# First expert stage: rolled steps on TensorE and ScalarE, first products of 512 columns, a stacked low-rank product, hinted region loops

### Which function is being tuned?

```python
cap = int(T * CAP_FACTOR / E)              # 320
for k in range(K):
    ...
    h = gelu(jnp.einsum('ecd,edf->ecf', buf, w1) + b1[:, None, :])
    y = jnp.einsum('ecf,efd->ecd', h, w2) + b2[:, None, :]
    a = jnp.einsum('ecr,erd->ecd', gelu(jnp.einsum('ecd,edr->ecr', buf, wd)), wu)
    y = y + a
    ...
sh = gelu(xt @ sw1 + sb1) @ sw2 + sb2
sh = sh + gelu(xt @ swd) @ swu
out = out + 0.2 * sh
```

### What does the change do?

- TensorE: steps 2 to 13 of a region become a loop of three rounds with four steps each; steps 1 and 14 to 16 stay unrolled. ScalarE: the 16 steps become a loop of two rounds, except in region 0. The inner loops carry no hint.
- The first product is made in one piece of 512 columns where four tiles are used, and in two halves of 320 where five are. The banks of `hb` no longer rotate: the first piece always goes to bank 0, the second to bank 1. A first product waits for gelu of the step before.
- The low-rank product: the high, low and raw parts of the activations are stacked on partitions, with two rows of ones, against stacked weights with the bias, so each tile takes one matmul instead of three. VectorE makes one more copy for it. The host lays the weights out in 98 rows.
- The region loops of every engine are opened with a hint for the back edge.
- The row count of an expert is read before the low-rank branch instead of after it.

```diff
--- before.py
+++ after.py
@@ -1250,9 +1250,10 @@
         g_raw = sb("g_raw", [P, 2, REGION])
         gh, gl = sb("g_hi", [P, 2, REGION], F32R), sb("g_lo", [P, 2, REGION], F32R)
         a_raw = sb("branch_g_raw", [RANK, REGION])
-        ah, al = sb("branch_g_hi", [P, REGION], F32R), sb("branch_g_lo", [P, REGION], F32R)
-        wub_raw = sb("wu_b2_raw", [RANK + 1, D])
-        wubh, wubl = sb("wu_b2_hi", [P, D], F32R), sb("wu_b2_lo", [P, D], F32R)
+        a_stack = sb("branch_g_stack", [P, REGION], F32R)
+        wub_raw, wub = sb("wu_b2_raw", [3 * RANK + 2, D]), sb("wu_b2_stack", [P, D], F32R)
         wd_raw = sb("wd_raw", [P, E + 1, KC * RANK])
         wdh, wdl = sb("wd_hi", [P, KC, RANK], F32R), sb("wd_lo", [P, KC, RANK], F32R)
         b1 = sb("b1_sb", [P, (E + 1) * FC])
@@ -1280,28 +1281,41 @@
+            def regions(first, last):
+                return nc.Fori(first, last, engines=[eng.engine], hint_back_edge=True)
             body(0, 0, 4, (0, 4))
-            with eng.Fori(1, B - 1) as v:
+            with regions(1, B - 1) as v:
                 body(v, 0, 4, (0, 4))
             body(B - 1, 0, 4, (1, 5))
-            with eng.Fori(B, B + E - 1) as v:
+            with regions(B, B + E - 1) as v:
                 body(v, v - (B - 1), 5, (v - (B - 2), 5))
             body(B + E - 1, E, 5, None)
-        def half_of(tiles, half):
+        def halves(tiles):
+            if tiles == 4:
+                return [(S, slice(0, S))]
             n = tiles * P // 2
-            return n, slice(half * n, (half + 1) * n)
-        def by_filling(eng, v, tiles, steps):
+            return [(n, slice(0, n)), (n, slice(n, 2 * n))]
+        def by_filling(eng, v, tiles):
             if tiles == 4:
-                return steps(4)
+                return lambda steps: steps(4)
             filled = eng.value_load(routing.filled[0:1, bass.ds(v - B, 1)], min_val=0, max_val=REGION)
-            with eng.If(filled > 4 * P):
-                steps(5)
-            with eng.Else():
-                steps(4)
+            def choose(steps):
+                with eng.If(filled > 4 * P):
+                    steps(5)
+                with eng.Else():
+                    steps(4)
+            return choose
+        def splits_of_g(v, a):
+            return (STEPS + 1) * v + (a + 2 if not isinstance(a, int) or a >= 0 else 0)
         def order(tiles):
@@ -1367,9 +1381,8 @@
                     before = splits(v, tiles)
                     if c == 0:
                         pe.wait_ge(x_loaded, 16 * v + 16)
-                        if not first:
-                            pe.wait_ge(gelu_done, 2 * STEPS * v - 2)
                     elif c in (None, 1):
                         if not first:
                             pe.wait_ge(gelu_done, 2 * STEPS * v)
                     else:
@@ -1381,70 +1394,81 @@
                         mm.then_inc(xt5_full, 1)
                     else:
                         for t in range(4):
-                            mm = pe.transpose(hb[:, 1 + c % 2, t * P:(t + 1) * P],
+                            mm = pe.transpose(hb[:, 2 - c % 2, t * P:(t + 1) * P],
                                               x_raw[:, t, c * P:(c + 1) * P], k.ident[:, :])
                         mm.then_inc(xt_full, 1)
                 def body(v, w, tiles, after):
-                    def hidden(a, used):
-                        width = RANK if a == 0 else P
-                        if a == 0:
+                    def multiply(out, wh, wl, rows):
+                        for c in range(KC):
+                            pe.matmul(out, wh[:, c, :], xh[:, c, rows], start=(c == 0), stop=False)
+                            pe.matmul(out, wh[:, c, :], xl[:, c, rows], start=False, stop=False)
+                            mm = pe.matmul(out, wl[:, c, :], xh[:, c, rows], start=False, stop=(c == KC - 1))
+                        return mm
+                    def hidden(a, parity, used):
+                        width = RANK if parity is None else P
+                        if parity is None:
                             pe.wait_ge(xt_split, splits(v, tiles) + tiles)
                             pe.wait_ge(branch_split, 2 * v + 2)
                             wh, wl = wdh, wdl
                         else:
                             pe.wait_ge(w1_split, FC * v + a)
-                            wh, wl = w1h[:, (a - 1) % 2, :, :], w1l[:, (a - 1) % 2, :, :]
-                        for half in range(2):
-                            n, rows = half_of(used, half)
-                            pe.wait_ge(gelu_done, 2 * STEPS * v + max(2 * a + half - 2, 0))
-                            out = hb[0:width, (2 * a + half) % 3, 0:n]
-                            for c in range(KC):
-                                pe.matmul(out, wh[:, c, :], xh[:, c, rows], start=(c == 0), stop=False)
-                                pe.matmul(out, wh[:, c, :], xl[:, c, rows], start=False, stop=False)
-                                mm = pe.matmul(out, wl[:, c, :], xh[:, c, rows], start=False, stop=(c == KC - 1))
-                            mm.then_inc(h_full, 1)
-                    def output(a, used, turns={}):
-                        if a == 0:
+                            wh, wl = w1h[:, 1 - parity, :, :], w1l[:, 1 - parity, :, :]
+                        parts = halves(used)
+                        for i, (n, rows) in enumerate(parts):
+                            if parity is not None:
+                                pe.wait_ge(gelu_done, 2 * (STEPS * v + a) + i + 1 - len(parts))
+                            mm = multiply(hb[0:width, i, 0:n], wh, wl, rows)
+                            mm.then_inc(h_full, 2 // len(parts))
+                    def output(a, parity, used, turns={}, last=False):
+                        if parity is None:
                             pe.wait_ge(y_taken, v)
-                            sh, sl, wh, wl = ah, al, wubh[:, :], wubl[:, :]
                         else:
                             pe.wait_ge(w2_split, FC * v + a)
-                            i = (a - 1) % 2
-                            sh, sl, wh, wl = gh[:, a % 2, :], gl[:, a % 2, :], w2h[:, i, :], w2l[:, i, :]
-                        pe.wait_ge(g_split, STEPS * v + a + 1)
-                        span = tiles if a == 0 else used
+                        pe.wait_ge(g_split, splits_of_g(v, a))
+                        span = tiles if parity is None else used
                         for t in range(span):
                             tile = slice(t * P, (t + 1) * P)
-                            pe.matmul(y[:, t, :], sh[:, tile], wh, start=(a == 0), stop=False)
-                            pe.matmul(y[:, t, :], sh[:, tile], wl, start=False, stop=False)
-                            mm = pe.matmul(y[:, t, :], sl[:, tile], wh, start=False,
-                                           stop=(a == STEPS - 1 or t >= used))
+                            if parity is None:
+                                mm = pe.matmul(y[:, t, :], a_stack[0:3 * RANK + 2, tile], wub[0:3 * RANK + 2, :],
+                                               start=True, stop=(t >= used))
+                            else:
+                                sh, sl = gh[:, parity, tile], gl[:, parity, tile]
+                                wh, wl = w2h[:, 1 - parity, :], w2l[:, 1 - parity, :]
+                                pe.matmul(y[:, t, :], sh, wh, start=False, stop=False)
+                                pe.matmul(y[:, t, :], sh, wl, start=False, stop=False)
+                                mm = pe.matmul(y[:, t, :], sl, wh, start=False, stop=last)
                             if t == span - 1:
                                 mm.then_inc(y_done, 1)
                             for c in turns.get(t, []):
                                 turn(v + 1, after[1], c)
                     def steps(used):
-                        for a in range(1, STEPS):
-                            hidden(a, used)
-                            if a < STEPS - 1 or not after:
-                                output(a - 1, used)
+                        hidden(1, 1, used)
+                        output(0, None, used)
+                        with pe.Fori(0, 3) as i:
+                            for n in range(2, 6):
+                                hidden(4 * i + n, n % 2, used)
+                                output(4 * i + (n - 1), (n - 1) % 2, used)
+                        for a in (14, 15):
+                            hidden(a, a % 2, used)
+                            output(a - 1, (a - 1) % 2, used)
+                        hidden(STEPS - 1, 0, used)
                         if not after:
-                            output(STEPS - 1, used)
+                            output(STEPS - 2, 1, used)
+                            output(STEPS - 1, 0, used, last=True)
                             return
                         turn(v + 1, after[1], 0)
```

(85 more changed lines are left out.)

### Where does the old version spend its time?

How to read it: one execution, slowest core, us unless ns; L and a number is a source line. 1 busy time by engine, 2 the same in 40 slices (tenths; PEclk the granted TensorE clock), 3 DMA queues, 4 the chain that set the end, 5 groups by cost and what they waited for, 6 DMA issues and landing times. The chain is left out here.

```text
span 2797.0 us, 34564 instructions
## 1 busy us (share of the span) xinstructions
PE 2323.5 (83%) x11859; PEld 1747.0 (62%) x11860; DVE 1186.1 (42%) x1890; ACT 773.3 (28%) x1402; POOL 742.1 (27%) x617
## 2 busy tenths in 40 slices
PE   6977888794999999989899998989937771799980
PEld 4663333253988988979779897978914441466650
DVE  3325777496444344333434333344436753011114
ACT  4313555311233233222222222223212210121211
POOL 0003666451622221111112111112243414100006
PEclk9987999986999999999999999999967885899995
DMA  6347566125642143030331313132144205511215
GB/s 240 136 162 189 169 204 177 31 79 229 205 154 105 61 155 125 32 131 31 132 129 61 130 36 126 77 115 80 61 166 135 90 27 208 201 65 63 67 52 192
DMA packets 104811, 337.49 MB, mean 121 GB/s; under 512 B 10284, under 2 KB 10668, under 8 KB 88416
## 3 DMA queue, kind: packets, MB, share of 16 engines
q1 hardware_dynamic: 78400, 251.72, 26.8%
q0 software_dynamic: 18736, 64.50, 6.2%
q10 hardware_dynamic: 7504, 19.01, 1.8%
HBM read 239.03 MB, written 96.03 MB: 120 GB/s over the span
## 5 line engine op out<-in xcount | busy, mean ns | idle before, releaser
L1357 POOL TENSOR_TENSOR e_w_lo<-e_w_raw,e_w_hi 128x512 fp32r<-128x512 f32 x192 | 257.3, 1340 | 1034.7 <-ACT e_w_hi L1472 1034.7
L1405 PE MATMUL e_h<-e_x_hi,e_w_hi 128*128 128x256 f32 (+1 forms) x1536 | 448.0, 292 | 6.5 <-ACT e_branch_g_raw L1484 4.2
L1407 PE MATMUL e_h<-e_x_hi,e_w_lo 128*128 128x256 f32 (+1 forms) x1536 | 448.5, 292 | 0.0
L1406 PE MATMUL e_h<-e_x_lo,e_w_hi 128*128 128x256 f32 (+1 forms) x1536 | 448.4, 292 | 0.0
L1568 DVE CAST e_g_hi<-e_g_raw 128x640 fp32r<-128x640 f32 (+1 forms) x192 | 91.8, 478 | 653.4 <-ACT e_g_raw L1484 653.1
L1425 PE MATMUL e_y<-e_w_hi,e_g_hi 128*128 128x512 f32 x832 | 330.5, 397 | 0.0
L1426 PE MATMUL e_y<-e_w_lo,e_g_hi 128*128 128x512 f32 x832 | 326.0, 392 | 0.0
L1427 PE MATMUL e_y<-e_w_hi,e_g_lo 128*128 128x512 f32 x832 | 324.2, 390 | 0.0
L1405 PEld LDWEIGHTS e_h<-e_x_hi,e_w_hi 128*128 128x128 f32 x1536 | 292.8, 191 | 14.7 <-issue 6.4
L1484 ACT ACTIVATE e_g_raw<-e_h,e_b_sb 128x256 f32<-128x256 f32 (+1 forms) x384 | 189.4, 493 | 405.4 <-PE e_h L1407 394.4
L1406 PEld LDWEIGHTS e_h<-e_x_lo,e_w_hi 128*128 128x128 f32 x1536 | 292.9, 191 | 7.0
(11 more groups left out here) (240 smaller groups left out, 3303.7 us busy)
## 6 DMA issues: line engine op xcount, KB each, us to landing
e_w_raw<-in_w SPq DMA_DIRECT2D x96, 1024.0 KB, 6.9
dispatch<-zero_rows POOLq DMA_DIRECT2D x19, 1024.0 KB, 9.6
qk_parts<-a_parts SPq DMA_DIRECT2D x16, 1024.0 KB, 4.3
a_stacks<-qk_parts SPq DMA_DIRECT2D x32, 512.0 KB, 8.0
wmod_sb<-in_wmod SPq DMA_DIRECT2D x12, 1024.0 KB, 11.2
e_x_raw<-dispatch SPq DMA_DIRECT2D x8, 1280.0 KB, 9.8
expert_out<-e_y_sb ACTq DMA_DIRECT2D x8, 1280.0 KB, 10.3
e_x<-dispatch SPq DMA_DIRECT2D x39, 256.0 KB, 2.7
```

Of the source, the lines that this page charges most:

```text
L1357: pool.tensor_tensor(w2l[:, c % 2, :], w2_raw[:, c // GROUP % 2, c % GROUP, :], w2h[:, c % 2, :].bitcast(F32), ALU.subtract).then_inc(w2_s ...
L1405: pe.matmul(out, wh[:, c, :], xh[:, c, rows], start=(c == 0), stop=False)
L1406: pe.matmul(out, wh[:, c, :], xl[:, c, rows], start=False, stop=False)
L1407: mm = pe.matmul(out, wl[:, c, :], xh[:, c, rows], start=False, stop=(c == KC - 1))
```

### How fast was the old version?

| | |
|---|---|
| time, median of 3 | 2798.99 us (2794.02 to 2800.51) |
| the profiled execution | 2798.66 us, span 2797.0 us |
| mean granted clock of TensorE | 0.91 |
| TensorE matmul busy | 2323.5 us, 83% of the span |
| VectorE, ScalarE, GpSimd busy | 1186.1, 773.3, 742.1 us |
| in the window 690 to 2060 us: TensorE, VectorE, ScalarE, GpSimd busy | 1279.59, 536.31, 382.22, 302.43 us |

### What happened to the run time?

New time over old: 0.9707, so faster.

The changed kernel takes 2714.89 us in the median of 4 runs (2713.99 to 2715.43) against 2796.51 us: a ratio of 0.9707, 95% interval 0.969 to 0.9724. That is 82 us, or 2.9%, less.

The account below looks back on a forecast made before the run. TensorE was taken to bound the first expert stage, standing still at region boundaries. Gains of 48 + 7 + 15 + 26 less 8 and 3 made 85 us, so 2714 us, range 2694 to 2746.

Parts of the forecast that it names:

- stops of TensorE at the region boundaries: Expert loop boundaries: rolled versions with a hint should jump like the shared loop, gaining 4 x 9.9 + 2 x 2.6 us.
- jumps into the four-tile version: Expert loop on TensorE: jumps into the four-tile version cost about 3 us more, which should be gained.
- matmuls at the lower clock after stops: TensorE after long stops: matmuls start 0.27 us apart at a fallen clock; without stops about 7 us come back.
- first products of 512 columns: Eight regions with four tiles used: first product from 2.87 to 2.75 us on 16 steps each, 15 us gained.
- low-rank product in one matmul: Low-rank product falls from 2.75 us to a third: 1.8 us on four regions, 2.3 on eight, 26 us gained.
- waits at step 1, most of them for ScalarE: First product of step 1 waits until ScalarE empties the low-rank bank: about 1 us on eight regions, minus 8.
- jumps of the inner loops: Inner loop jumps on TensorE may cost 0.1 us each, minus 3 us in all.
- main cause: TensorE at expert boundaries: stops read as code loaded after jumps that reach too far; unrolled program size decides, 48 us.
- strongest way to end slower: Each of 24 unhinted inner back edges loads code at 3.4 us or more, long stops stay: about 2850 us; slower 0.03.

### Why was the prediction right?

2714 us were predicted and 2714.9 measured. The mechanism was right; that the number is right to 1 us is luck. The forecast took 85 us off 2799, and the change took 82 us off 2796.5. The stage itself became 88.8 us shorter, and 6 us of that were lost outside it, which the forecast did not have. The terms, in us gained:

| term | predicted | measured |
|---|---|---|
| stops of TensorE at the region boundaries | 45 | 45.6 |
| jumps into the four-tile version | 3 | in the waits below |
| matmuls at the lower clock after stops | 7 | 7.6 |
| first products of 512 columns | 15 | about 20 |
| low-rank product in one matmul | 26 | about 24 |
| waits at step 1, most of them for ScalarE | -8 | -6.7 |
| jumps of the inner loops | -3 | none to be seen |
| sum | 85 | 90.5, where the stage shows 88.8 |

**The main cause held: the unrolled code of TensorE was too long for its jumps.** Of the 88.8 us that the stage lost, 45.6 are stops and 7.6 the slow matmuls behind them. With TensorE alone unrolled again in the changed kernel, hints kept, the stage became 30.2 us longer and three stops of 10.2 to 11.0 us were back; with hints alone on the kernel before, it became 19.6 us shorter. The four long stops were 10.78, 11.04, 11.02 and 10.97 us before, and of all six one of 3.77 is left. Counting two instructions (load and multiply) for each matmul of the program, one round of the expert loop has 2588 before and 1156 after; with TensorE unrolled again it has 2164 and stops, while the shared loop of the kernel before had 1256 and did not, and the changed kernel with first products in halves has 1348 and, like the changed kernel, a stop at one back edge. So what is too long lies between 1348 and 2164 instructions, counted this way, in these runs. The traffic of the first code queue follows: 106 packets before, 93 with hints alone, 79 with TensorE unrolled again, 37 in the changed kernel. Between 1200 and 1850 us, in the expert loop, the four have 52, 38, 32 and none: long code is loaded anew in every region, the short code runs six regions without a load.

The Trainium skill (Runtime: NRT & Kernel Launch, section "Instruction fetch mechanics") says that code comes in blocks of 16 KiB, that TensorE holds 2048 instructions, and that a taken branch to code outside a window of two such blocks waits for a fetch. The packets agree with the blocks (1.74 MB in 106 is 16.4 KB each), and 2048 lies inside the bounds just given. The window of two blocks does not fit TensorE here: by the section's 256 instructions a block it would hold 512, and a round of 1156 went on without a packet.

**The hint was given credit that it does not have.** The prediction put the gain down to rolling with a hint. With the hints alone taken out of the changed kernel the stage takes 1253.9 us, against 1252.2 with them: in the short code it changes nothing on TensorE. In the long code it removed the stops of 3.4 and 3.7 us after four-tile regions, and left 8.7 to 10.3 us after five-tile ones. A five-tile region ends with a jump over the code of the four-tile version, which the hint does not cover. That the rest of a long stop is this jump is read from where it stands, no run took the jump away alone; what removed it is the shorter code of TensorE.

**The strongest way to end slower did not come.** It had each inner back edge load code, at 3.4 us or more. From step 2 to the end of a region the timeline of TensorE in the changed kernel shows no idle time in any of the twelve, but for 0.25 us in the last; in the third shared region every step from 3 to 14 takes 5.44 us, those behind a back edge too. And the changed kernel loads less code, not more.

**The size of the terms.** Boundary stops: predicted 45 us, measured 45.6. The slow matmuls after a stop: predicted 7 us, and that was about right. In the kernel before, the granted clock fell behind all six stops, the short ones too. The first four windows are the first long stop, the first 2.6 us after it, the next 2.8 and the next 8; the fifth begins 1.4 us after the short stop that ends at 1453.46. The number after the last bracket is the granted clock:

```profile
1205.80:1216.50 10.70, 0.01 (x1) 0.00 (x0) 1.03 (x2) 2.54 (x5) 0.00 (x0) 0.66 0.87 299
1216.60:1219.20 2.60, 2.60 (x10) 1.68 (x11) 0.00 (x0) 0.00 (x0) 0.00 (x0) 0.50 0.14 53
1219.20:1222.00 2.80, 2.80 (x20) 2.24 (x19) 0.00 (x0) 0.77 (x2) 0.00 (x0) 0.96 0.03 6
1222.00:1230.00 8.00, 8.00 (x48) 7.39 (x47) 6.87 (x8) 2.29 (x5) 3.28 (x2) 1.00 0.00 0
1454.90:1458.30 3.40, 3.40 (x15) 2.18 (x14) 0.00 (x0) 0.00 (x0) 0.00 (x0) 0.50 0.98 302
```

TensorE was idle for 10.8 us and then ran at 0.50 of full speed, its lower level of 1.2 GHz, for 11 matmuls, at 0.267 us instead of 0.147 each: 1.3 us. Over the six stops it is 77 matmuls and 9.1 us; behind the one stop that is left it is 13 matmuls and 1.6 us.

Products of 512 columns: predicted 15 us at 0.12 us a step, too little. From step 3 on a whole step went from 5.62 to 5.44 us, 0.15 in the first product and 0.03 in the second behind it; the first products of steps 1 and 2 gained nearly nothing (5.75 and 5.74 us together). A region with four tiles used gains 2.5 us, eight of them 20. With the halves of 256 put back alone the kernel took 19 us more.

The low-rank product: predicted 26 us; 1.6 us on each of the four shared regions and 2.1 on each of the eight experts make about 24. With each of its matmuls issued three times again, shared regions took 1.5 us more and four of the experts 2.1 to 2.3.

**The new wait was seen, but not where all of it comes from.** Predicted were 8 us for waiting until ScalarE has taken the low-rank product, about 1 us on each of the eight regions with four tiles used. Waits at step 1 sum to 13.2 us now (11.5 on that gelu), against 6.5 before, all of those at the jump into the four-tile version. In the second to fourth shared regions a wait is 0.8 us, near the 1 that was expected; in the first it is 2.2 us, and the granted clock falls to 0.50 behind it (8 matmuls at 0.427 us instead of 0.227, 1.6 us that no term of the forecast has). After a five-tile region that ends without a stop it is 1.5 to 2.1 us, because TensorE now arrives without its long stop while ScalarE is still busy. The timeline of ScalarE in the changed kernel at such a boundary:

```profile
1320.06 2.54 ACT L1529 COPY e_y_sb<-e_y 128x512 f32<-128x512 f32 x5 [0.87 <-PE e_y L1443]
1322.78 0.40 ACTq L1532 DMA_DIRECT2D expert_out<-e_y_sb  x1
1325.05 0.74 ACT L1494 ACTIVATE e_branch_g_raw<-e_h 32x320 f32<-32x320 f32 x2 [2.45 <-issue]
```

It copies the finished region out for 2.54 us, stands for 2.45 us on nothing that the profile shows, and only then takes the low-rank product. A wait that a long stop had covered has become visible. Moving the low-rank product to another bank did not help: 10.1 us were then spent waiting for VectorE's split, and the kernel took 2712.0 us, the same within the interval. Each of these waits ends with the third instruction of the split, the copy of 1.4 to 1.5 us that the stacking added (0.5 in the last region), so part of this wait is a price of the stacking that the prediction put at nothing. How large it is stays open: no run left the third copy out.

**What stays open.** The one stop of 3.8 us, at the first back edge of the expert loop, is there in every rolled version, with the hint (3.77 us) and without (3.88 us). The trace shows that code is loaded there: the first code queue has a packet at 1195.9 us, as the stop begins, and then none until 1851 us. That the four-tile version has not been run by then may be the reason; this was not tried. Nor was ScalarE unrolled alone, so what its loop contributes is not known.

### What carries over to other kernels?

Where an engine stands still at a loop boundary for several microseconds on nothing that the profile shows, count the instructions of the loop's body, both sides of a branch included, and look at the packets of the code queues; here rolling an inner loop was worth more than either tuning of the products inside (taken back alone, it cost 27 us against 19 and 18). A hint at the back edge helped only where the body was too long, and left most of the stop behind a jump over the untaken side of a branch. When a stop goes away, ask which engine had used it to catch up: part of the gain comes back as a wait for that engine. Before you move a buffer to be rid of a wait, look at what stands next in the chain: here it was a copy that the change itself had added.

### What did the runs show of the hardware?

- The inner loops cost nothing that can be seen: 24 back edges of TensorE (two in each of 12 regions) with a body of four steps left no idle time in the timeline, which shows it from 0.15 us on.
- A matmul on 128 by 128 weights costs a little more than its columns: starts lie 0.120 us apart at 256 columns, 0.147 at 320 and 0.227 at 512, which is about 0.0135 us on top of a straight line of 0.417 ns a column in each case.
- Behind a group of 256- or 320-column matmuls the first few 512-column ones start 0.23 to 0.24 us apart instead of 0.227.
- In the kernel before the granted clock of TensorE was at its lower level, 0.50, for the first 2.8 to 3.7 us of work behind the stops of 10.8 to 11.0 us, and for 3.4 us that began 1.2 to 1.5 us into the work behind the stops of 3.4 and 3.7 us.
